# Attention scores in four row tiles, and key tiles of the probabilities added on GpSimd

**Trace summary.** The page is one execution under the profiler, slowest core; times in us unless marked ns, Lnnn a source line. Parts: engine busy times, 40 slices in busy tenths (PEclk is TensorE's granted clock), DMA queues, the critical chain, the costliest instruction groups (busy, mean ns, idle before and its releaser), DMA issues.

```text
span 1499.7 us, 26201 instructions
## 1 busy us (share of the span) xinstructions
PE 1415.6 (94%) x8808; PEld 976.9 (65%) x8808; DVE 1011.1 (67%) x2722; ACT 488.3 (33%) x905; POOL 514.7 (34%) x1000
## 2 busy tenths in 40 slices
PE   6999999698999999999999999999999999999995
PEld 5878888574557655766575657565756675567553
DVE  4888887564857685668566846674768476847682
ACT  2222212013531453144314431443154315331532
POOL 0365465512521252135213421342143214321421
PEclk9999999899999999999999999999999999999998
DMA  5242431517763375337534752475247514761532
GB/s 191 85 141 98 142 125 58 193 14 229 235 213 75 120 232 195 78 132 229 182 77 144 236 171 69 144 249 165 62 145 255 168 53 158 243 176 42 183 99 35
DMA packets 140092, 219.15 MB, mean 146 GB/s; under 512 B 19152, under 2 KB 86224, under 8 KB 139936
## 3 DMA queue, kind: packets, MB, share of 16 engines
q1 hardware_dynamic: 123824, 191.75, 37.0%
q0 software_dynamic: 16144, 25.74, 9.4%
HBM read 183.77 MB, written 33.98 MB: 145 GB/s over the span
## 4 chain that ended last, share of the span: by engine, by line
PE 55%; issue 17%; DVE 3%; ACT 2%; POOL 2%; DMA 1%; DVEq 0%; POOLq 0%; ACTq 0%
PE ring L1157 8%; PE ea L1134 6%; PE ring L57 6%; PE ring L1237 6%; PE ring L1172 5%; PE eb L1134 5%; PE sum_bank L1202 5%; PE ring L1186 5%; PE o_bank L1202 5%; PE eb L1222 5%; DVE stack_q L1104 2%; DMA out_rows<-ye,now_s 1%; ACT stack_q L972 1%; PE ea L1142 1%; ACT prob L945 1%
## 5 line engine op out<-in xcount | busy, mean ns | idle before, releaser
L810 POOL TENSOR_TENSOR pool_idle<-pool_zero 128x1 f32<-128x1 f32 x296 | 68.1, 230 | 794.0 <-PE ea L1124 351.8
L1035 DVE CUSTOM_DVE_ANT_0 ring<-ring,mask 128x512 f32<-128x512 f32 (+3 forms) x512 | 234.4, 519 | 55.3 <-issue 55.3
L945 ACT ACTIVATE prob<-ring 128x512 f32<-128x512 f32 x320 | 163.4, 614 | 0.1
L57 PE MATMUL ring<-w_h,xo_h 128*128 128x512 f32 x384 | 154.8, 403 | 2.8 <-DVE xo_l L1058 1.4
L57 PE MATMUL ring<-w_h,xo_l 128*128 128x512 f32 x384 | 151.7, 395 | 0.0
L57 PE MATMUL ring<-w_l,xo_h 128*128 128x512 f32 x384 | 151.4, 394 | 0.0
L77 POOL DMA_INDIRECT slots<-entry,row_u x128 | 135.1, 1055 | 37.3 <-issue 37.3
L1042 DVE RECIPROCAL t<-sum_bank 128x512 f32<-128x512 f32 x32 | 107.4, 3358 | 59.2 <-PE sum_bank L1202 58.4
L1186 PE MATMUL ring<-stack_q,stack_k 98*128 98x512 f32 (+3 forms) x512 | 118.3, 350 | 19.6 <-ACT stack_q L972 10.1
L1157 PE MATMUL ring<-ident,parts 128*96 128x128 f32 x1024 | 123.6, 274 | 8.8 <-POOL parts L857 7.1
L1186 PEld LDWEIGHTS ring<-stack_q,stack_k 98*128 98x128 f32 x512 | 82.1, 188 | 68.9 <-issue 23.5
(11 more groups left out here) (157 smaller groups left out, 2613.3 us busy)
## 6 DMA issues: line engine op xcount, KB each, us to landing
wgu<-in_w_gate SPq DMA_DIRECT2D x64, 768.0 KB, 6.6
wgu<-in_w_up SPq DMA_DIRECT2D x64, 768.0 KB, 8.7
wdn<-in_w_down SPq DMA_DIRECT2D x64, 768.0 KB, 6.1
x_in<-in_x SPq DMA_DIRECT2D x8, 1024.0 KB, 6.0
xn_rows<-xn SPq DMA_DIRECT2D x8, 1024.0 KB, 4.5
out_rows<-y_out SPq DMA_DIRECT2D x32, 256.0 KB, 2.0
qk<-xn_rows SPq DMA_DIRECT2D x8, 1024.0 KB, 12.2
out_rows<-wo_out POOLq DMA_DIRECT2D x8, 1024.0 KB, 9.7
```

The lines of the kernel that those rows point to most:

```text
L57: last = nc.tensor.matmul(out, left(a, c), right(b, c), start=(m == 0), stop=(m == len(terms) - 1))
L945: nc.scalar.activation(to, scores, ACT.Exp, scale=SCALE).then_inc(exp_done, 1)
L1035: last = nc.vector.tensor_tensor_reduce(out=part, in0=part, in1=mask[:, S - width:S], scale=1.0, scalar=-3e38, op0=ALU.add, op1=ALU.max, a ...
```

**Timings so far.**

| | before |
|---|---|
| time, median of 3 runs | 1504.95 us (1503.51 to 1505.48) |
| profiled execution: time, span | 1501.36 us, 1499.7 us |
| busy PE, PEld | 1415.6 us (94%), 976.9 us (65%) |
| busy DVE, ACT, POOL | 1011.1 us (67%), 488.3 us (33%), 514.7 us (34%) |
| chain that ended last | PE 55%, issue 17%, DVE 3% |

**Computes.**

```python
x = L0_attn_hidden_states                    # (8, 512, 512)
xn = _layernorm(x, axis=-1)
# attention: q, k, v = xn @ W.T as 16 heads of 32; q, k turned by rope
q = q * cos + rotate_half(q) * sin
k = k * cos + rotate_half(k) * sin
scores = jnp.einsum('bhqd,bhkd->bhqk', q, k) / math.sqrt(HD)
scores = jnp.where(causal, -jnp.inf, scores)
attn = jax.nn.softmax(scores, axis=-1)
out = jnp.einsum('bhqk,bhkd->bhqd', attn, v)
out = out.transpose(0, 2, 1, 3).reshape(B, S, H)
out = jnp.einsum('bsh,oh->bso', out, Wo)
# experts: 64 of them, up to 64 tokens each
g = jax.nn.silu(jnp.einsum('ech,ehi->eci', x_ec, w_gate))
u = jnp.einsum('ech,ehi->eci', x_ec, w_up)
y = jnp.einsum('eci,eih->ech', g * u, w_down)
...
return x + attention(xn) + ffn(xn)
```

**Patch.** The stacks are gone. Rotated q and k are transposed once per token tile, 32 transposes of 128x128 per sequence, and split there into a high and a low part. Each score product of a group becomes three products per head, with 32 rows each; the four heads of the group lie in the four row tiles of TensorE and write to four banks, the whole ring ("a fill", three of them per group and direction). The causal mask is added by four bf16 products of 128 columns per head and query tile, the maxima by a product with ones. VectorE takes the maxima, and ScalarE the exponentials, over four heads at once. GpSimd adds up the probabilities of the four key tiles, in three adds per group, and the ones matrix multiplies 128 + 384 columns per head in place of 512 + 384 + 256 + 128. The scores of a group now alternate with the exponentials' scores of the group before and the values of the one before that. The expert weights come in four chunks of rows, and the transposes of the next sequence's input move to the end of the present one, from a buffer of their own. The diff, cut to its core (of the functions that it replaces on TensorE the removed lines are not repeated; they stand in the listing above):

```diff
-        ring = [bank(f"ring{j}") for j in range(4)]
+        ring = ctx.enter_context(nc.psum_tensor("ring", [P, 4, 512], F32))
         o_bank, sum_bank = bank("o_bank"), bank("sum_bank")
         ea, eb = bank("ea"), bank("eb")
...
+        S_FILLS = ((3,), (2, 0), (1,))
+        T_FILLS = ((0,), (1, 3), (2,))
+        FILLS = len(S_FILLS)
...
+                def causal(g, fill):
+                    pool.wait_ge(exp_done, START + FILLS * (NG * i + g) + fill + 1)
                     take_wait()
-                    for h in (2 * pair, 2 * pair + 1):
-                        for view in (prob[:, h, 0:1024].rearrange("p (a b) -> p a b", a=2)[:, :, 0:P],
-                                     prob[:, h, 896:1152].rearrange("p (a b) -> p a b", a=2)):
-                            nc.gpsimd.affine_select(out=view, in_=view, compare_op=ALU.is_ge, fill=0.0, base=0,
-                                                    pattern=[[0, 2], [1, P]], channel_multiplier=-1)\
-                                .then_inc(masked, 1)
-                duplicate(0)
+                    for t in T_FILLS[fill]:
+                        view = prob[:, :, KOFF[t]:KOFF[t] + P]
+                        nc.gpsimd.affine_select(out=view, in_=view, compare_op=ALU.is_ge, fill=0.0, base=0,
+                                                pattern=[[0, GH], [1, P]], channel_multiplier=-1).then_inc(masked, 1)
+                def add_keys(g, first, second, out, n):
+                    if n:
+                        pool.wait_ge(rest_ready, START + 3 * (NG * i + g) + n)
+                    pool.wait_ge(masked, START + NT * (NG * i + g) + (3 if n < 2 else 4))
+                    take_wait()
+                    nc.gpsimd.tensor_tensor(out, first, second, ALU.add).then_inc(rest_ready, 1)
+                def keys(t, q):
+                    return prob[:, :, KOFF[t] + (q - t) * P:KOFF[t] + (NT - t) * P]
...
+                        causal(g - 1, 0)
+                        causal(g - 1, 1)
+                        if g >= 2 or type(i) is not int or i:
+                            pool.wait_ge(sum_done, START + NG * i + g - 1)
+                            take_wait()
+                        add_keys(g - 1, keys(0, 1), keys(1, 1), rest, 0)
+                        add_keys(g - 1, rest[:, :, 2 * P:], keys(3, 3), rest[:, :, 2 * P:], 1)
...
+                        causal(g - 1, 2)
+                        add_keys(g - 1, rest[:, :, P:], keys(2, 2), rest[:, :, P:], 2)
...
+                def exps(g, fill):
+                    act.wait_ge(*full(i, "t", g, fill, GH - 1))
+                    t, col, width = list(t_blocks(fill))[-1]
+                    width += col
+                    to = KOFF[T_FILLS[fill][0]]
+                    nc.scalar.activation(prob[:, :, to:to + width], ring[:, :, 0:width], ACT.Exp, scale=SCALE)\
+                        .then_inc(exp_done, 1)
...
+                def peaks(g, fill):
+                    if fill == 0:
+                        dve.wait_ge(shift_lo, START + NG * i + g)
+                    dve.wait_ge(*full(i, "s", g, fill, GH - 1))
+                    for t, col, width in s_blocks(fill):
+                        nc.vector.tensor_reduce(peak[:, t], ring[:, :, col:col + width], AX_X, ALU.max)\
+                            .then_inc(s_read, 1)
...
+                def turn(n):
+                    t, j = TILES[n]
+                    b = acquire("turn", n)
+                    pe.wait_ge(qk_ready, START + 2 * NT * i + n + 1)
+                    for g in range(NG):
+                        last = nc.tensor.transpose(b[:, g * P:(g + 1) * P], qk[:, n % 2, g * P:(g + 1) * P], ident[:])
+                    last.then_inc(ring_full, 1)
+                def scores(g, fill):
+                    for s, value in quad_released(i, "s", g, fill):
+                        pe.wait_ge(s, value)
+                    banks = [bank_of("s", g, fill, h) for h in range(GH)]
+                    if g == 0 and fill == 0:
+                        pe.wait_ge(turn_ready, START + 2 * NT * (i + 1))
+                    for t, col, width in s_blocks(fill):
+                        for a, c in ((0, 0), (0, 1), (1, 0)):
+                            for h, b in enumerate(banks):
+                                d = slice(HD * h, HD * (h + 1))
+                                nc.tensor.matmul(b[:, col:col + width], turned[a][d, 0, g, t * P:(t + 1) * P],
+                                                 turned[c][d, 1, g, 0:width], start=(a + c == 0), stop=False,
+                                                 skip_group_check=True)
+                        for j in range(4):
+                            for h, b in enumerate(banks):
+                                d = slice(HD * h, HD * (h + 1))
+                                last = nc.tensor.matmul(b[:, col + width - P:col + width], causal_parts[d, 0, j],
+                                                        causal_parts[d, 1, j], start=False, stop=(j == 3),
+                                                        skip_group_check=True)
+                    last.then_inc(ring_full, 1)
+                def scores_t(g, fill):
+                    for s, value in quad_released(i, "t", g, fill):
+                        pe.wait_ge(s, value)
+                    banks = [bank_of("t", g, fill, h) for h in range(GH)]
+                    if fill == 0:
+                        pe.wait_ge(shift_in, START + NG * i + g + 1)
+                    for t, col, width in t_blocks(fill):
+                        for a, c in ((0, 0), (0, 1), (1, 0)):
+                            for h, b in enumerate(banks):
+                                d = slice(HD * h, HD * (h + 1))
+                                nc.tensor.matmul(b[:, col:col + width], turned[a][d, 1, g, t * P:(t + 1) * P],
+                                                 turned[c][d, 0, g, S - width:S], start=(a + c == 0), stop=False)
+                        for h, b in enumerate(banks):
+                            d = slice(HD * h, HD * (h + 1))
+                            last = nc.tensor.matmul(b[:, col:col + width], ones_r[d, :],
+                                                    shift_rows[d, S - width:S], start=False, stop=True)
+                    last.then_inc(ring_full, 1)
...
+                def sums(g, q):
+                    if q == 0:
+                        pe.wait_ge(shift_in, START + NG * i + min(g + 2, NG))
+                        if g == NG - 1:
+                            pe.wait_ge(o_inv, START + 2 * (NG * i + g))
+                    pe.wait_ge(rest_ready, START + 3 * (NG * i + g) + (3 if q else 1))
+                    for h in range(GH):
+                        moving = rest[:, h] if q else prob[:, h, 0:P]
+                        last = nc.tensor.matmul(sum_bank[h * HD:(h + 1) * HD, q:S if q else P], ones[:], moving,
+                                                start=True, stop=True, skip_group_check=True)
+                    if q:
+                        last.then_inc(sum_done, 1)
...
+                if is_first(i):
+                    pe.wait_ge(wo_ready, START + NT)
+                    for k in range(KC):
+                        turn_x(0, k)
+                project(*TILES[0])
+                for n in range(1, len(TILES)):
+                    project(*TILES[n])
+                    turn(n - 1)
+                project(0, 2)
+                turn(len(TILES) - 1)
+                project_v(1)
+                if is_first(i):
+                    expert_rows(0, 0)
+                    expert_gate_up(0, 0)
+                    expert_turn(0, 0)
                     expert_down(0)
+                    pe.wait_ge(const_set, 2)
+                for g in range(NG + 1):
+                    pair = g and (g < PAIRS or more)
+                    next_pair = g < NG and (g + 1 < PAIRS or more)
+                    if g < NG:
+                        scores(g, 0)
+                    if g == 0:
+                        project_v(2)
+                    else:
+                        shifts(g - 1)
+                        if g >= 2:
+                            values(g - 2, (0,))
+                        if pair:
+                            expert_gate_up(i, g, range(3, KC))
+                        if g >= 2:
+                            sums(g - 2, 0)
+                        scores_t(g - 1, 0)
+                        if g == 1:
+                            project_v(3)
+                        else:
+                            values(g - 2, REST)
+                            sums(g - 2, P)
+                        if pair:
+                            expert_turn(i, g)
+                    if g < NG:
+                        scores(g, 1)
+                        if g:
+                            expert_down(g)
                     if g:
+                        scores_t(g - 1, 1)
                     if next_pair:
                         expert_rows(i, g + 1)
```

(24 more changed lines are left out.)

**Effect.** The kernel now needs 7.1% more time.

The kernel became slower: 1610.42 us, median of four runs (1607.94 to 1611.62), against 1504.23 us; ratio 1.0707, 95% interval 1.0684 to 1.073. The profiled execution spans 1610.0 us.

A forecast was written before the change was run, and what follows sets the result against it. TensorE was taken to set the pace in the attention groups. 138 us removed less 61 us added leaves 77 us saved, plus 25 us at the seams: 1400 us predicted, range 1310 to 1560.

The forecast's parts named there:

- an estimated 25 us more from gaps at the seams: Between sequences: the next sequence's input is now turned early, closing gaps, 25 us saved beyond the 77 us.
- 138 us for transposes and ones columns: Attention groups on TensorE: 93 us saved by fewer stacking transposes, 45 us by 512 ones columns per head, not 1280.
- 61 us for the score products: Score products on TensorE: 44 sets of four row tiles at 0.18 us, 1.9 us more per group, 61 us added.
- the four row tiles of a set work side by side: Score products on TensorE: the four tiles of a set mostly parallel, an estimated 0.18 us per set.
- The rival of serial loads: Row-tile loads run one after another: 21 us against 6.0 us, 15 us more per group, about 1,850 us; slower overall 0.23.
- turn work saved on TensorE into time saved: Attention groups: TensorE sets the pace with hardly a gap, so its net 77 us less work counts as kernel time.
- The expert and value products put between roughly cover: Ring fills: these products occupy TensorE while all four banks are emptied; an exponential of 2048 columns costs about 2 us.
- GpSimd's adds within their period: Three adds of 3072 elements in all per group, an estimated 5 us, within 24 us, one group ahead of the reader.

**Why the prediction was wrong.**

It said 1400 us (1310 to 1560), faster; the kernel took 1610.42 us, 7% slower than 1504.23 us.

- **The main cause** is one step of VectorE that moved at the seam between two sequences. The changed kernel scales the first expert pair's output before it rotates q and k, not after. This scaling waits for the store of the sequence before, 99.3 us in seven seams; the rotation stands behind it, and TensorE behind the rotation, 69.8 us in seven waits, after which it starts at a granted clock of 0.50 to 0.56. With this step alone put back behind the rotation the kernel took 1524.53 us: 85.9 of the 106.2 us lost are this.
- **The step that failed there** is "an estimated 25 us more from gaps at the seams". It counted only what leaves the seam, the turning of the next input, and did not follow VectorE's order there. In place of 25 us saved stand 69.8 us of new waiting on TensorE, and the clock after them. There was hardly room for such a saving either: in one sequence before, TensorE stood for 3.65 us of 148.30 us.
- **TensorE's work: right, with more saved than forecast.** The prediction took off 138 us for transposes and ones columns and added 61 us for the score products, 77 us saved, in the belief that the four row tiles of a set work side by side. They do: 512 loads of 201 ns are busy for 27.2 us in all, 0.21 us for each set of four. The Trainium skill, "TensorEngine Tiling (Array Packing)", section "Key Properties", says that different tiles can load weights and multiply in parallel; the trace agrees, with these 27.2 us. Taken at full clock, by adding up busy time x granted clock over stretches of 1 us from 300 us on, TensorE's work fell from 1146.8 to 1047.1 us, by 99.7 us. The rival of serial loads, 1,850 us, did not come true.
- **The second step that failed** is to turn work saved on TensorE into time saved. With the scaling put back, at 1524.53 us, the kernel is still slower than before, although TensorE has some 106 us less work (1040.6 against 1146.8 us). It stands 72.2 us more (156.3 against 84.1 us) and loses 56.9 us more to the lower clock (58.6 against 1.7 us, the same sums, busy time x what is missing of the clock).
- **"The expert and value products put between roughly cover" the emptying of the banks: right for the banks, wrong for the products.** In the rounds with new scores TensorE hardly waits for a bank that ScalarE empties (one wait, 2.0 us, in the last sequence), and 4.5 us in nine times for one that VectorE empties. The 35.6 us of such waits that the profile counts (15.8 + 10.6 + 9.2) stand at the ends of the sequences, where no new scores are left to put between, and at the seams. But the expert product that was to cover the emptying waits itself, 51.6 us in 32 times: in the 23 long ones, 1.9 to 2.0 us each, the copy of its rows stands on ScalarE behind the exponential of a whole fill, 1.88 us. In all TensorE lost 65.3 us to the lower clock where it had lost 1.7 us, the starts after the seams among them. That is why 99.7 us less work shows, over the same stretches, as only 36.1 us less busy time (1148.5 against 1112.4 us).
- **GpSimd's adds within their period: right in time, wrong in effect.** They take 7.1 us per group (3.4 + 2.4 + 1.3), not 5; the selects that the prediction took them from, 532 ns for 256 elements, give 6.4 us for 3072. They run nearly ahead of their reader, which waits 5.5 us in all. But some VectorE steps that meet them stand until they end: the negation of the maxima, 16 numbers per partition, took 800 ns on average instead of 184 ns, and 2265 ns when the expert rows came earlier. With the scaling put back and the expert rows turned and copied one step earlier, taking the adds out brought 1533.83 us down to 1495.42 us, though TensorE then multiplies 1280 columns again. How much of that is the stretched steps, and how much TensorE's own waits for GpSimd, was not separated. In the changed kernel itself taking the adds out cost 9.4 us, for 35.8 us more work on TensorE. The Trainium skill, "SBUF — State Buffer", section "SBUF: two separate sides", says that VectorE and GpSimd share a pair of ports as an exclusive lock, held for a whole instruction, which VectorE takes in a two-port mode or with two inputs from SBUF. The trace agrees as to the lock: in the changed kernel 24 of the 32 negations begin inside an add, and they end 0.03 to 0.05 us after it; the other eight take 0.18 us. That the negation runs in a two-port mode no run shows.
- **What stays open.** Even the best of these kernels, with the scaling put back, the expert rows one step earlier and no adds (1495.42 us), is only 0.5% faster than before, though its rounds take 22.05 us instead of 24.85 us. Its sequence takes 148.5 us, as before (148.3 us):

```profile
666.15:814.45 148.30, 144.65 (x942) 95.33 (x941) 98.90 (x269) 53.07 (x100) 46.07 (x106) 1.00 0.51 157
744.45:892.97 148.52, 139.84 (x1421) 85.94 (x1421) 75.43 (x96) 41.13 (x52) 33.91 (x70) 0.98 0.50 157
```

  The first line is the kernel before, the second the best one (length, then busy us and count of TensorE, its weight loads, VectorE, ScalarE and GpSimd, the granted clock, DMA share, GB/s). TensorE stands for 8.7 us in place of 3.7 us, and by the same sums loses 3.1 us to the lower clock in place of nothing; this uses up its 7.9 us less work. A fifth round at the end, with no new scores in it, waits again on ScalarE (1.98 and 1.12 us in this sequence), and so does the seam (2.2 us). No run took these waits away.

**What to carry to other kernels.**

When a step moves in an engine's order, read what it waits for at the seams of the loop, not only what it computes: an in-order engine passes the wait on to all that stands behind. A ring whose every fill takes all banks has no second buffer, so list, fill by fill, what the engine does in between and whether that work is itself ready. Work given to GpSimd is not free for VectorE: look for VectorE steps whose mean grew in the profile, and at what ran beside them.

**What the runs showed of the hardware that was not expected.**

- A negation on VectorE that meets a GpSimd add takes up to 2.98 us in place of 0.18 us and ends with the add; the rows of means show it first (800 ns in the changed kernel, 2265 ns with the expert rows one step earlier, 183 ns without the adds). A subtraction with two inputs from SBUF ends 0.54 to 0.62 us after the add in which it begins (22 times in the changed kernel). Not every step is hit: the maxima, which VectorE reads from PSUM, take 1488 ns on average with the adds and 1489 ns without.
- Some short waits cost twice. After a wait of about 2 us for the copied rows TensorE ran at a granted clock of 0.53 in the stretch 1045.6 to 1049.2 us, mostly at the lower level, 1.2 GHz (columns as in the lines above):

```profile
1043.60:1045.60 2.00, 0.03 (x3) 0.03 (x2) 0.84 (x1) 1.85 (x2) 0.56 (x2) 1.00 0.95 347
1045.60:1049.20 3.60, 3.60 (x28) 1.63 (x32) 0.00 (x0) 0.00 (x0) 3.60 (x5) 0.53 0.61 227
```

  In the changed kernel 23 of these waits last 1.9 to 2.0 us, and the 3.6 us behind 14 of them had a granted clock of 0.53 to 0.59; behind the other nine, and behind the nine waits of 0.7 to 0.8 us, it was 1.00.

- With useless products put into that wait, in the kernel with VectorE's scaling put back behind the rotation (1524.53 us), the clock was 1.00 in the 3.6 us behind each of the 24 short waits that were left (0.3 to 0.7 us) and most rounds were 0.8 us shorter, and yet the kernel was 17.5 us slower than without them: five gaps at the seams, 28.2 us in all, took more than the clock gave back. A transfer of the instruction queue lies in each gap; that TensorE waited for it is not shown.
